# A graph-attention kernel: no memsets between the row gathers, and another order of work in the first stage

### What is the reference?

```python
feat_all = jnp.einsum('ni,rhid->rnhd', layernorm(x), conv_weights)
feat_src_e = feat_all[edge_type, edge_src]
feat_dst_e = feat_all[edge_type, edge_dst]
el = jnp.sum(feat_src_e * attn_l[edge_type], axis=-1)
er = jnp.sum(feat_dst_e * attn_r[edge_type], axis=-1)
e = jax.nn.leaky_relu(el + er, negative_slope=0.2)
m = jax.ops.segment_max(e, edge_dst, num_segments=N_NODES)
ex = jnp.exp(e - m[edge_dst])
denom = jax.ops.segment_sum(ex, edge_dst, num_segments=N_NODES)
alpha = ex / denom[edge_dst]
h = jax.ops.segment_sum(alpha[..., None] * feat_src_e, edge_dst, num_segments=N_NODES)
x = x + h.reshape(N_NODES, 256) + h_bias
# then: x + sum over 8 experts of cw[:, e] * (gelu(layernorm(x) @ W1[e] + b1[e]) @ W2[e] + b2[e]),
# where cw holds the two largest softmax gates of each node and is 0 elsewhere
```

### What was edited?

In the second stage the fills behind the row gathers are gone, with their tile, their one-byte end mark and their semaphore. In the first stage the order changes: the two attention vectors are loaded by DMA straight into all partitions, where TensorE broadcast them through PSUM and ScalarE copied them out; the first group of node tiles has 3 tiles and is loaded and normalized first, and TensorE transposes and multiplies from there on; the first edges of the runs go through two other PSUM banks. VectorE computes the left and the right half of the attention weights apart, the left one ahead of the rest of the seeks. The seeks are split 18 to VectorE and 13 to ScalarE (16 and 15 before), and the run gathers start when VectorE's 18 are done, in place of all 31. The scores of the first three tiles are computed together, later ones at once. `hn` shares the tile `z`.

```diff
--- before.py
+++ after.py
@@ -162,14 +162,15 @@
     BANK = 512
     FB = FEAT // BANK
     RB = BANK // D
-    GROUPS = ((0, 5), (5, 10), (10, 20), (20, 30))
+    GROUPS = ((0, 3), (3, 10), (10, 20), (20, 30))
+    LANDED = (10, 18, 23, 27, 30, 31)
     RANKED = ((0, 10), (10, 20), (20, 30))
-    LAG = 2
+    TOGETHER = 3
     NSTG = 4
     NXT = 4
-    AT_OFFS, AT_DEG, AT_NB = 13, 25, 27
+    AT_OFFS, AT_DEG, AT_NB = 12, 23, 24
     J1 = J + 1
-    JD0, JD = 6, 16
+    JD0, JD = 6, 18
     CF = EJ // SEARCH
     assert GROUPS[-1][1] == T and RANKED[-1][1] == W
 
...
@@ -271,6 +272,12 @@
         parts = spread(TN)
         NP = 16 * len(parts)
 
+        def landing_of(j):
+            return next(g for g, hi in enumerate(LANDED) if j < hi)
+
+        def scores_behind(i):
+            return range(TOGETHER) if i == TOGETHER - 1 else range(i, i + 1) if i >= TOGETHER else range(0)
+
         starts_at = {lo: i for i, (lo, hi) in enumerate(RANKED)}
 
         def group_of(i):
@@ -285,13 +292,12 @@
                 for a, b in parts:
                     sp.dma_start(x_all[a:b, lo:hi, 0:D], x_v[a:b, lo:hi, :]).then_inc(x_in[g], 16)
 
+            load_x(0)
             for a, b in parts:
                 sp.dma_start(dst_sb[a:b, :], dst_v[a:b, :]).then_inc(dst_in, 16)
-            for i, a in enumerate((attn_l, attn_r)):
-                sp.dma_start(attn_row[0:1, i * FEAT:(i + 1) * FEAT], a.rearrange("r h d -> (r h d)").unsqueeze(0)
-                             ).then_inc(attn_in, 16)
-            load_x(0)
+            sp.dma_start(attnb[:, 0, :], attn_l.rearrange("r h d -> (r h d)").partition_broadcast(P)).then_inc(attn_in[0], 16)
             load_x(1)
+            sp.dma_start(attnb[:, 1, :], attn_r.rearrange("r h d -> (r h d)").partition_broadcast(P)).then_inc(attn_in[1], 16)
             for a, b in parts:
                 sp.dma_start(src_sb[a:b, :], src_v[a:b, :]).then_inc(et_in, 16)
                 sp.dma_start(typ_sb[a:b, :], typ_v[a:b, :]).then_inc(et_in, 16)
@@ -332,11 +338,12 @@
                 for h in range(H):
                     g.memset(stage[i][:, :, h * HC + HD:h * HC + HD + 1], 1.0).then_inc(cols_ok, 1)
 
-            pool.wait_ge(chunk_ok, 1)
             for j in range(J1):
+                if j in (0, JD):
+                    pool.wait_ge(chunk_ok, 1 if j == 0 else 2)
                 g.indirect_dma_start(dchunk[:, j, :], None, dst.rearrange("(c e) -> c e", e=SEARCH),
                                      bass.IndirectOffsetOnAxis(chunk_u[:, j:j + 1], 0)
-                                     ).then_inc(chunk_in[min(j // 10, 2)], 16)
+                                     ).then_inc(chunk_in[landing_of(j)], 16)
 
             pool.wait_ge(rank_ok, 1)
             pool.wait_ge(zero_out, 16)
@@ -369,12 +376,6 @@
             st.did(v.tensor_copy(slot_id[:], slot_i[:]))
             go(v.tensor_copy(node_f[:], node_i[:]))
             v.tensor_scalar(node_h[:], node_f[:], -0.5, None, ALU.add).then_inc(node_ok, 1)
-            dve.wait_ge(dst_in, NP)
-            go(v.tensor_copy(firsts[:], dst_sb[:].rearrange("p (c e) -> p c e", e=SEARCH)[:, :, 0]))
-            dve.wait_ge(ident_ok, 1)
-            v.tensor_tensor(first_x[:], bc(firsts[:], 1, TN), bc(ident[0:TN, 0:TN], 2, CF), ALU.mult
-                            ).then_inc(first_x_ok, 1)
-
             def norms(g):
 
                 lo, hi = GROUPS[g]
@@ -396,34 +397,45 @@
                     go(v.tensor_scalar(seek[:], first_b[:], node_f[:, j:j + 1], 0.0, ALU.is_lt, ALU.add,
                                        accum_out=cnt[:, j:j + 1]))
 
-            dve.wait_ge(first_ok, 2)
-            seeks(0, JD0)
-            norms(0)
-
-            dve.wait_ge(bcast_free, 2 * FB)
-            dve.wait_ge(conv_in, 16 * KD)
-            for lr in range(2):
+            def attention(lr):
+
+                dve.wait_ge(attn_in[lr], 16)
                 for k in range(KD):
                     go(v.tensor_tensor(scratch[:], wc[:, k, :], attnb[:, lr, :], ALU.mult))
                     go(v.tensor_reduce(wa[:, k, lr * RH:(lr + 1) * RH],
                                        scratch[:].rearrange("p (a d) -> p a d", d=HD), AX_X, ALU.add))
+
+            norms(0)
+            dve.wait_ge(dst_in, NP)
+            go(v.tensor_copy(firsts[:], dst_sb[:].rearrange("p (c e) -> p c e", e=SEARCH)[:, :, 0]))
+            dve.wait_ge(ident_ok, 1)
+            v.tensor_tensor(first_x[:], bc(firsts[:], 1, TN), bc(ident[0:TN, 0:TN], 2, CF), ALU.mult
+                            ).then_inc(first_x_ok, 1)
+
+            dve.wait_ge(first_ok, 2)
+            seeks(0, JD0)
+            norms(1)
+            dve.wait_ge(conv_in, 16 * KD)
+            attention(0)
             dve.sem_inc(wa_ok, 1)
-            norms(1)
-
             seeks(JD0, JD)
-            dve.wait_ge(sought, J1 - JD)
-            go(v.tensor_scalar(cnt[:, JD:J1], signs[:], 0.5, NF / 2, ALU.mult, ALU.add))
-            go(v.tensor_scalar(cnt[:], cnt[:], -1.0, 0.0, ALU.add, ALU.max))
-            v.tensor_copy(chunk_u[:], cnt[:]).then_inc(chunk_ok, 1)
+            go(v.tensor_scalar(cnt[:, 0:JD], cnt[:, 0:JD], -1.0, 0.0, ALU.add, ALU.max))
+            v.tensor_copy(chunk_u[:, 0:JD], cnt[:, 0:JD]).then_inc(chunk_ok, 1)
 
             dve.wait_ge(et_in, 2 * NP)
             v.scalar_tensor_tensor(out=erow[:], in0=src_sb[:], scalar=float(R), in1=typ_sb[:], op0=ALU.mult,
                                    op1=ALU.add).then_inc(erow_ok, 1)
+            attention(1)
             norms(2)
+            dve.wait_ge(sought, J1 - JD)
+            go(v.tensor_scalar(cnt[:, JD:J1], signs[:], 0.5, NF / 2, ALU.mult, ALU.add))
+            go(v.tensor_scalar(cnt[:, JD:J1], cnt[:, JD:J1], -1.0, 0.0, ALU.add, ALU.max))
+            v.tensor_copy(chunk_u[:, JD:J1], cnt[:, JD:J1]).then_inc(chunk_ok, 1)
 
             for j in range(J1):
-                if j % 10 == 0 and j < 30:
-                    dve.wait_ge(chunk_in[j // 10], 160 if j < 20 else 16 * (J1 - 20))
+                if j == 0 or j in LANDED:
+                    g = landing_of(j)
+                    dve.wait_ge(chunk_in[g], 16 * (LANDED[g] - j))
                 st.did(v.tensor_scalar(seek[:, 0:SEARCH], dchunk[:, j, :], node_f[:, j:j + 1], 0.0, ALU.is_lt,
                                        ALU.add, accum_out=inner[:, j:j + 1]))
                 st.wait()
@@ -488,15 +500,6 @@
             for k in range(KD):
                 act.dma_start(wc[:, k, :], conv[:, k, :]).then_inc(conv_in, 16)
 
-            for i in range(2 * FB):
-                act.wait_ge(bcast_ok, i + 1)
-                a.copy(attnb[:, i // FB, (i % FB) * BANK:(i % FB + 1) * BANK], feat_ps[i % FB][:]).then_inc(bcast_free, 1)
-            act.wait_ge(bcast_ok, 2 * FB + 2)
-            a.copy(first_b[:, 0:BANK], feat_ps[0][0:TN, :]).then_inc(first_ok, 1)
-            a.copy(first_b[:, BANK:NF], feat_ps[1][0:TN, 0:NF - BANK]).then_inc(first_ok, 1)
-            act.wait_ge(node_ok, 1)
-            act.wait_ge(first_ok, 2)
-
             def seeks(lo, hi):
                 for j in range(lo, min(hi, J1)):
                     if j > JD:
@@ -519,8 +522,6 @@
 
             def features(i):
 
-                if i + 2 < T:
-                    normalize(i + 2)
                 if i >= NSTG:
                     act.wait_ge(stored[i % NSTG], NP * (i // NSTG))
                 else:
@@ -531,6 +532,8 @@
                     act.wait_ge(feat_ok, i * FB + b + 1)
                     a.copy(stage[i % NSTG][:, b * RB:(b + 1) * RB, 0:AGG].rearrange("p r (h c) -> p r h c", h=H)[:, :, :, 0:HD],
                            feat_ps[b][0:TN, :].rearrange("p (r h d) -> p r h d", r=RB, h=H)).then_inc(feat_free[b], 1)
+                if i + 2 < T:
+                    normalize(i + 2)
 
             def scores(i):
 
@@ -544,16 +547,19 @@
                     act.dma_start(table_v[i][lo:hi, :], stage[i % NSTG][lo:hi].rearrange("p r c -> p (r c)")
                                   ).then_inc(stored[i % NSTG], 16)
 
-            seeks(JD, JD + 5)
             normalize(0)
             normalize(1)
             transposed(0)
-            for i in range(T + LAG):
-                if i < T:
-                    features(i)
-                if i >= LAG:
-                    scores(i - LAG)
-                seeks(JD + 5 + 2 * i, JD + 7 + 2 * i)
+            act.wait_ge(bcast_ok, 2)
+            a.copy(first_b[:, 0:BANK], off_ps[0:TN, :]).then_inc(first_ok, 1)
+            a.copy(first_b[:, BANK:NF], score_ps[0:TN, 0:NF - BANK]).then_inc(first_ok, 1)
+            act.wait_ge(node_ok, 1)
+            act.wait_ge(first_ok, 2)
+            for i in range(T):
+                features(i)
+                for k in scores_behind(i):
+                    scores(k)
+                seeks(JD + 2 * i, JD + 2 + 2 * i)
 
         @block.tensor
         def _(pe):
@@ -583,34 +589,27 @@
             def node_scores(i):
                 if i >= 1:
                     pe.wait_ge(stage_ok, i)
+                else:
```

(65 more changed lines are left out.)

### Where does the old version spend its time?

One profiled execution on the slowest core, in us unless ns is written; L12 is line 12 of the kernel. 1 busy time (PEld: TensorE's weight loads), 2 busy tenths in 40 slices (PEclk: granted clock), 3 DMA queues, 4 the chain that ended last, 5 costly groups with the idle time before them and its releaser, 6 DMA issues.

```text
span 1874.2 us, 28834 instructions
## 1 busy us (share of the span) xinstructions
PE 1304.6 (70%) x6897; PEld 1043.8 (56%) x6897; DVE 1286.9 (69%) x2572; ACT 787.0 (42%) x2841; POOL 1331.7 (71%) x1702
## 2 busy tenths in 40 slices
PE   4999970008677478686867677776858685868677
PEld 1444430007566367575757566666757574757575
DVE  4725013548887778786868696978788787868781
ACT  2644430205444345453535354444445454544441
POOL 0163567868878788888888888888888888888800
PEclk9999985558888688888888888897978788978888
DMA  6365769323333333333333333333333333333400
GB/s 161 109 195 168 205 186 276 100 77 98 98 90 98 86 98 99 98 98 99 99 100 97 98 99 98 98 94 99 100 99 98 98 98 99 96 99 99 95 5 4
DMA packets 86548, 202.09 MB, mean 108 GB/s; under 512 B 32445, under 2 KB 44663, under 8 KB 82341
## 3 DMA queue, kind: packets, MB, share of 16 engines
q0 software_dynamic: 57552, 147.97, 29.4%
q10 hardware_dynamic: 9596, 33.95, 6.0%
q1 hardware_dynamic: 19201, 18.44, 3.7%
HBM read 160.14 MB, written 40.07 MB: 107 GB/s over the span
## 4 chain that ended last, share of the span: by engine, by line
POOL 52%; issue 19%; DVE 4%; POOLq 4%; PE 3%; ACT 1%; DMA 1%; DVEq 0%; ACTq 0%; SPq 0%
POOL rows L899 40%; POOL spacer L926 10%; PE y_ps L1500 2%; PE hid_ps L1486 2%; POOL out_dram L907 1%; POOL xrows L899 1%; ACT rows L1389 1%; POOLq L943 1%; POOLq L912 1%; POOLq L959 1%; DVE fold_ps L1066 1%; POOLq L802 1%; DVE xo L1223 0%; DMA xrows<-table,idx_x 0%; DVE rows L1062 0%
## 5 line engine op out<-in xcount | busy, mean ns | idle before, releaser
L899 POOL DMA_INDIRECT rows<-table,idx_st x982 | 943.3, 961 | 266.1 <-issue 242.9
L1500 PE MATMUL y_ps<-w,hT 128*128 128x256 f32 (+1 forms) x1920 | 517.7, 427 | 295.8 <-ACT hT L1379 295.8
L1500 PEld LDWEIGHTS y_ps<-w,hT 128*128 128x128 f32 (+1 forms) x1920 | 392.5, 211 | 384.6 <-ACT hT L1379 320.4
L1486 PE MATMUL hid_ps<-zT,w 128*128 128x128 f32 (+1 forms) x3840 | 489.9, 290 | 0.0
L1486 PEld LDWEIGHTS hid_ps<-zT,w 128*128 128x128 f32 x3840 | 479.0, 206 | 13.8 <-issue 10.8
L1389 ACT ACTIVATE rows<-rows,ex 128x65 f32<-128x65 f32 x1320 | 326.1, 346 | 113.5 <-DVE ex L1053 113.5
L1379 ACT ACTIVATE hT<-hid_ps,b1t 128x128 f32<-128x128 f32 (+1 forms) x960 | 269.6, 363 | 207.9 <-PE hid_ps L1486 207.9
L1066 DVE TENSOR_TENSOR fold_ps<-rows,fold_ps 128x780 f32<-128x780 f32 (+1 forms) x348 | 326.4, 938 | 28.4 <-DVE rows L1062 5.0
L579 PE MATMUL feat_ps<-wc,xnT 128*125 128x512 f32 x480 | 219.8, 602 | 0.5 <-ACT xnT L517 0.5
L926 POOL MEMSET spacer<- 128x400 uint8 x485 | 219.0, 451 | 0.2
L1062 DVE TENSOR_TENSOR rows<-rows,fold_ps 128x2340 f32<-128x2340 f32 (+1 forms) x76 | 189.7, 2529 | 3.9 <-DVE rows L1062 3.9
(11 more groups left out here) (197 smaller groups left out, 1130.9 us busy)
## 6 DMA issues: line engine op xcount, KB each, us to landing
table<-stage ACTq DMA_DIRECT2D x30, 924.0 KB
rows<-table,idx_st POOLq DMA_INDIRECT x982, 2.8
w<-in_L_ffn_W_dram SPq DMA_DIRECT2D x16, 512.0 KB, 13.8
node_row<-ranked SPq DMA_DIRECT2D x30, 132.0 KB, 2.3
table<-stage ACTq DMA_DIRECT2D x30, 107.2 KB
x_all<-in_x_dram SPq DMA_DIRECT2D x2, 1120.0 KB
wc<-_L_gnn_conv_weights_dram ACTq DMA_DIRECT2D x2, 1024.0 KB, 9.2
x_all<-in_x_dram SPq DMA_DIRECT2D x2, 560.0 KB
```

Of the source, the lines that this page charges most:

```text
L899: q.indirect_dma_start(buf[:, k, :], None, table, bass.IndirectOffsetOnAxis(idx[:, col + k:col + k + 1], 0)).then_inc(landed, 16)
L1486: last = t.matmul(hid_ps[e % 2][:, m * P:m * P + n], w1[:, e, k, m * P:(m + 1) * P], zT[:, k, 0:n], start=(k == 0), stop=(k == KD - 1))
L1500: last = t.matmul(y_ps[p % 2][0:n, (e % 2) * D:(e % 2 + 1) * D], hT[e % 2][:, k, 0:n], w2[:, e, k, :], start=(k == 0), stop=(k == KH - 1))
```

### What were the times without the change?

| | before |
|---|---|
| time, median of 3 runs | 1884.1 us (1881.79 to 1887.59) |
| profiled execution: its own time | 1875.88 us |
| its span | 1874.2 us |
| busy: TensorE / VectorE / ScalarE / GpSimd | 1304.6 / 1286.9 / 787.0 / 1331.7 us |
| row gathers (L899): count, busy, idle before them | 982, 943.3 us, 266.1 us |
| fills behind row gathers (L926): count, busy | 485, 219.0 us |
| chain of waits, share of the span: GpSimd / issue | 52% / 19% |
| granted TensorE clock, mean | 0.835 |

### What did the forecast say?

GpSimd's issue of row gathers was taken to bound the second stage. Gains of 80 us (steady stretch), 10 us (first windows) and 22 us (first stage) sum to -112 us, about 1772 us, put at 1775 us; range 1740 to 1868 us.

### Did it help?

Run time went down by 7.5%.

The changed kernel takes 1744.2 us (1740.5 to 1745.6) against 1884.0 us (1880.5 to 1889.8) for the kernel before: a ratio of 0.9251, 95% interval 0.9237 to 0.9265, 139.8 us less.

What follows compares the result with a forecast made beforehand.

Steps and rivals of the forecast that it cites:

- the largest term: Second stage, 480 to 1740 us: VectorE's 86.6 us of waits for rows to land go away, counted as 80 us.
- GpSimd's issue of gathers bounds the second stage: Second stage: a pair of gathers takes 2.53 us without its fill, not 2.83; 485 fills are about 145 us of GpSimd time.
- the only waits ahead of GpSimd's gathers are issue gaps: Second stage, 480 to 1740 us: GpSimd's gathers wait only for issue gaps, never for a free buffer.
- The first stage: Products begin near 18 us, not 41.20, without broadcasts ahead of them; the second stage begins about 22 us earlier.
- the first windows: Second stage, its first windows: GpSimd sets the pace there too, counted as 10 us of gain.
- the 3 us that the prediction added for longer gathers: Whole kernel: likeliest time put at 1775 us, not the summed 1772 us, for some longer gathers.
- VectorE's own chain sets the period: Second stage without row waits: VectorE's chain sets about 45 us a window, with GpSimd ahead at about 43.5 us.
- The rival that the prediction feared most: Second stage: unbroken row gathers slow to 1.51 us from 1.41, adding some 98 us, ending near 1960 us; slower 0.20.

### Why was the prediction right?

The predicted 1775 us (range 1740 to 1868) was 31 us above the measured 1744.2 us, which lies 4 us inside the lower end. The direction and the mechanism held; the largest term was sized too small.

**The main cause is GpSimd's time for the fills.** With only the fills taken away the kernel went from 1885.4 to 1769.8 us, and with fills of 1 byte in place of 400 bytes, all instructions and semaphores kept, to 1774.9 us. The prediction said that GpSimd's issue of gathers bounds the second stage and that two gathers need 2.53 us without the fill where they took 2.83 us; they took 2.50 us. The Trainium skill, in "Perfetto Trace Analysis", section "DMA Instruction — SWDGE (GPSIMD)", states that the interval shown for such a DMA ends when its descriptors are written, not when the data has moved; the traces agree, with 0.95 us for a gather's row and 2.8 us from issue to landing. So these rows are the engine's own time. While GpSimd sets the pace, what stands between two of them and is longer than the 0.30 us gap delays every later one: the fill of 0.45 us made a pair 2.83 us long, the one of 0.13 us left it at 2.50 us.

The prediction also said that the only waits ahead of GpSimd's gathers are issue gaps. That was misread; from 480 to 1740 us the kernel before has 23 more, behind the end marks of the fills:

```profile
POOL rows L899 <- POOL space_end L953: 21.1, 23, 0.9
```

The sum did not suffer from it, because it went by VectorE's waits and not by GpSimd's time.

**The first stage** was predicted to give 22 us, from products that begin near 18 us where they began at 41.20 us. They began at 18.72 us, 22.5 us earlier, and the second stage began 25.3 us earlier. With the reordered first stage alone the kernel took 1853.7 us, 31.7 us less by the medians and 25.75 us less by the start of the second stage in the traces.

**The term that was mis-sized is the steady part of the second stage.** The prediction took VectorE's wait for rows there, 86.6 us in 26 windows, as all that could be won, counted 80 us of it, and left the rest of the chain as long as it was. The same 26 windows, from the third tanh of the scores to the twenty-ninth, in the kernel before and in the changed one:

```profile
473.54 0.34 ACT L1345 ACTIVATE th<-e_diff 128x160 f32<-128x160 f32 x1 [4.23 <-DVE e_diff L1042]
1751.66 0.34 ACT L1345 ACTIVATE th<-e_diff 128x160 f32<-128x160 f32 x1 [6.43 <-DVE e_diff L1042]
...
435.61 0.34 ACT L1329 ACTIVATE th<-e_diff 128x160 f32<-128x160 f32 x1 [4.18 <-DVE e_diff L1026]
1614.84 0.34 ACT L1329 ACTIVATE th<-e_diff 128x160 f32<-128x160 f32 x1 [3.45 <-DVE e_diff L1026]
```

They took 1278.1 us before and 1179.2 us after, 98.9 us less. The waits of 86.6 us are gone; the other 12 us come from a shorter chain, which the prediction put at nothing. The other terms, by the same traces: the first windows gave 12.6 us where 10 us were predicted, the first stage 25.3 us where 22 us were, and the last windows, which were not counted, became 5.1 us longer. Together that is 131.7 us between the two spans, against a predicted sum of 112 us. The rest of the 31 us is the 8 us by which the profiled execution of before was faster than its median, and the 3 us that the prediction added for longer gathers.

**What shortened the chain by 12 us** is read from the traces and not tested by itself: TensorE's clock. In each window TensorE waits twice for ScalarE's `hT` (the activations of the experts' first layer), and behind each of the two waits it runs eight products of their second layer. From 480 to 1740 us of the kernel before, the second of these groups took 3.6 to 3.8 us in 11 of 26 windows and 2.0 us in the others. From 460 to 1600 us of the changed kernel it took 3.78 us in 1 of 25. In the kernel before the granted clock was 0.50 from 931.1 to 939.8 us, where both groups took 3.78 us, so this is the level of 1.2 GHz; the mean from 480 to 1740 us was 0.83, and 0.88 from 460 to 1600 us after the change. A slow pair of groups before, and the only one after:

```profile
1126.12 3.78 PE L1500 MATMUL y_ps<-w,hT 128*128 128x256 f32 x8 [5.22 <-ACT hT L1379]
1130.96 3.78 PE L1500 MATMUL y_ps<-w,hT 128*128 128x256 f32 x8 [1.06 <-ACT hT L1379]
...
687.27 3.78 PE L1484 MATMUL y_ps<-w,hT 128*128 128x256 f32 x8 [4.41 <-ACT hT L1363]
692.12 3.78 PE L1484 MATMUL y_ps<-w,hT 128*128 128x256 f32 x8 [1.06 <-ACT hT L1363]
```

In the changed kernel the second group lies on the chain of waits in every second window, as here in the window from 948.5 us (start, us, what):

```profile
961.44 2.00 PE y_ps L1484 x8
```

The one window in which it took 3.78 us was 43.3 us long (from 679.2 to 722.5 us), where the others of its kind take about 41 us. Of the 11 slow groups before, 5 lie in windows of this kind; at 2.4 us each they come to 12 us. That is an estimate from these rows, and no run holds the clock still. That the clock can move a window by 1.6 us is shown by the run with two folds less on VectorE, where a wait of 5.2 us came before the 3.78 us. The length of that wait does not decide it alone: in the kernel before the second group took 2.00 us behind a first wait of 4.49 us, and above it took 3.78 us behind one of 4.41 us. The Trainium skill's "TensorE: Matmul & The Clock Gate", section "What's actually happening", states the same two levels, 1.2 and 2.4 GHz; the granted 0.50 and 1.00 agree.

**"VectorE's own chain sets the period" was half right.** The prediction said that VectorE's chain, with ScalarE and TensorE behind it, sets the period once its wait for rows is gone. GpSimd left the chain of waits (52% before, 4% after), and VectorE waited for rows in the first three windows only. But the chain goes through VectorE in one window and through ScalarE and TensorE in the next, and with two folds of 0.98 us less on VectorE in each window the kernel gained 8.7 us, not the 58 us that VectorE's pace in every window would give, nor the 28 us of every second one.

**The rival that the prediction feared most did not occur.** It said that long unbroken runs of row gathers might slow down to the 1.51 us of the gathers of `dchunk`, and end near 1960 us. The row gathers kept 0.95 + 0.30 us, 961 ns on average in both kernels. The gathers of `dchunk`, 125 rows each, take 1.21 us in both kernels with nothing between them; so their longer time was no sign of what unbroken row gathers would do. What makes them longer was not tried.

**Where the gain ends.** With half of the fills put back into the changed kernel it took 1782.5 us and GpSimd had 45% of the chain again. GpSimd's pace without fills and that of the other chain lie close together: from 450 to 1600 us GpSimd waits only 47.4 us for VectorE.

### What carries over to other kernels?

Read an engine's pace from the distance between the starts of its instructions, not from their lengths: here an instruction that fitted into the gap which is there anyway (0.13 us in 0.30 us) was free, and one of 0.45 us cost 0.33 us each time (2.83 against 2.50 us a pair) while GpSimd set the pace. When a bottleneck is relieved, the wait that it caused is the first estimate of the gain (here 86.6 of 98.9 us); then ask which waits of TensorE get shorter or longer, because its clock can add to the gain or take it back. Waits that lie behind an engine's last work are no slack: count them in the stretch where the work is.

### What was not expected of the hardware?

A memset of one byte behind a row gather took 0.13 us and delayed nothing: the next gather began 0.19 us behind it, against 0.30 us behind a gather. And 1.5 us that VectorE saved in one window came back in the next as 1.8 us in one group of eight TensorE products (3.78 us at the granted clock 0.50, 2.00 us in the changed kernel), after a wait that was 0.94 us longer (5.20 against 4.26 us).
